# A sequence layer in eight cores: weight conversion on two engines, and a new order of transfers, statistics and transposes

## The diff under test

- `set_piece` takes the place of the first pass's branch in `set_load`. Of the four pieces of a set, 0 and 1 are converted by ScalarE (issued after the copy of product 5 in `run_set`), 2 and 3 by GpSimd. There is a fifth load buffer, and each piece number has its own.
- At the turn from the sets to the down product, `get_tile` is called for five ring tiles first; the eight transposed loads of h2 for the next pass follow one by one after ring tiles 0 to 7.
- At the seam, the eight h2 loads of pass 0 are issued in block 6 (after m = 11) and not at the start of block 7; the first weight loads come from ScalarE's queue; the five `hs_add` steps and the first two sets' pieces have other places in block 7; the last block's second-norm statistics and normalizations move into the first eight sets.
- In block 0 the statistics of the next tiles take the place of the last four evacuations, which follow the transposes; the D term of two tiles (7 and 11) goes to VectorE (`dterm_dve`).

```diff
...
@@ -314,6 +318,17 @@
                 add(i)
 
             return [lambda i=i: step(i) for i in range(len(quarters))]
+
+
+        tdv = [None]
+
+        def dterm_dve(gi, c):
+            q = slice(c * 512, (c + 1) * 512)
+            tok = DVE.do(lambda e: e.tensor_tensor(
+                TDV[:], HTM[gi % 4][:, q], DBC[:, q], ALU.mult), ln1_applied[gi], dbc_loaded, tdv[0])
+            tdv[0] = DVE.do(lambda e: e.tensor_tensor(
+                XT[gi % NX][:, q], XT[gi % NX][:, q], TDV[:], ALU.add), tok)
+            dterm_done[gi, c] = tdv[0]
 
         def tanh(b, n, mm):
             tok = ACT.do(lambda e: e.activation(
@@ -352,7 +367,7 @@
                 XT[slot][:, s * 512:(s + 1) * 512], PS[:, bank, :],
                 XT[slot][:, s * 512:(s + 1) * 512], ALU.add), mm, dterm_done[4 * b + g, s])
             bank_free[bank] = tok
-            if b > 0:
+            if 0 < b < NBLK - 1:
                 ln2_piece[b, g] = piece(2 + g, s, slot, tok)
             return tok
 
@@ -361,9 +376,9 @@
         tile_ev = {}
 
         def ln2_stats(b, g):
-            if b == 0:
+            if b in (0, NBLK - 1):
                 for c in range(4):
-                    ln2_piece[b, g] = piece(2 + g, c, g, tile_ev[g])
+                    ln2_piece[b, g] = piece(2 + g, c, (4 * b + g) % NX, tile_ev[g])
             ln2_nmr[b, g] = rsqrt(8 + g, combine(8 + g, 2 + g, ln2_piece[b, g]))
 
         def ln2_apply(b, g):
@@ -376,13 +391,13 @@
 
         def store_x1(b, g, ev):
             gi = 4 * b + g
-            x1_stored[gi] = (ACT if b == NBLK - 1 else SP).dma(
+            x1_stored[gi] = (ACT if gi > 25 else SP).dma(
                 L_X1W[gi % NX], lambda e: e.dma_start(
                     out=x1_d[gi * 128:(gi + 1) * 128, :], in_=XT[gi % NX][:]), ev)
 
         def store_h2(b, g):
             gi = 4 * b + g
-            h2_stored[gi] = (ACT if b == NBLK - 1 else SP).dma(
+            h2_stored[gi] = (ACT if gi > 25 else SP).dma(
                 L_H2W[g % 2], lambda e: e.dma_start(
                     out=h2_d[gi * 128:(gi + 1) * 128, :], in_=H2T[g % 2][:]), ln2_applied[gi])
 
...
@@ -409,13 +424,11 @@
 
 
         def lq_buf(i):
-            if i < 9:
-                return i % 3
-            if i < 4 * NSET:
-                return (3 + i - 9) % 4
-            return (i - 4 * NSET) % 3
-
-        def load_lq(i):
+            if i >= 4 * NSET:
+                return (i - 4 * NSET) % 3
+            return 4 if i % 4 == 3 and i >= 40 else i % 4
+
+        def load_lq(i, queue=None):
             if i < 4 * NSET:
                 n, k = i // 4, i % 4
                 src = (wui if n % 2 else wgi)[2 * (n // 2) + k // 2, :, (k % 2) * 1024:(k % 2 + 1) * 1024]
@@ -423,9 +436,9 @@
                 t, k = (i - 4 * NSET) // 2, i % 2
                 src = wdi[t, :, k * 1024:(k + 1) * 1024]
             bf = lq_buf(i)
-            lq_loaded[i] = SP.dma(
+            lq_loaded[i] = (queue or SP).dma(
                 L_LQ[bf], lambda e: e.dma_start(out=LQ[bf][:], in_=src), lq_user[bf],
-                *(buf_free["lqc"] if bf == 3 else buf_free["lq"]))
+                *buf_free["lq", max(bf, 2)])
 
 
         def load_next_lq(i):
@@ -435,24 +448,29 @@
                     return
 
 
+        def set_piece(n, k, engine):
+            bf, i = n % 2, 4 * n + k
+            before = {0: [3, "d2"], 1: [7], 2: [6], 3: [4, "d1"]}[k]
+            tokens = [lq_loaded[i], set_img.get(n - 2), buf_free[bf]] + [
+                prod.get((n - 2, x)) or add_tok.get((n - 2, x)) for x in before]
+            dst, src = SETW[bf][:, k, :], LQ[lq_buf(i)][:]
+            if engine is ACT:
+                slot_tok[n, k] = ACT.do(lambda e: e.activation(
+                    dst, src, AF.Identity, bias=NEGZ[:], scale=1.0), negz, *tokens)
+            else:
+                slot_tok[n, k] = POOL.do(lambda e: e.tensor_scalar(
+                    dst, src, -128.0, None, ALU.add), *tokens)
+            lq_user[lq_buf(i)] = slot_tok[n, k]
+            load_next_lq(i)
+
+
         def set_load(p, n):
             q, bf = NSET * p + n, n % 2
-            if p == 0:
-                for k in range(4):
-                    before = {0: [3, "d2"], 1: [7], 2: [6], 3: [4, "d1"]}[k]
-                    i = 4 * n + k
-                    slot_tok[q, k] = POOL.do(lambda e, k=k, i=i: e.tensor_scalar(
-                        SETW[bf][:, k, :], LQ[lq_buf(i)][:], -128.0, None, ALU.add),
-                        lq_loaded[i], *[prod.get((q - 2, x)) or add_tok.get((q - 2, x))
-                                        for x in before], set_img.get(n - 2), *buf_free[bf])
-                    lq_user[lq_buf(i)] = slot_tok[q, k]
-                    load_next_lq(i)
-            else:
-                tok = SP.dma(
-                    L_SET[bf], lambda e: e.dma_start(out=SETW[bf][:, 0:4, :], in_=gu_img[n]),
-                    set_img[n], prod.get((q - 2, 6)) if n >= 2 else None, *buf_free[bf])
-                for k in range(4):
-                    slot_tok[q, k] = tok
+            tok = SP.dma(
+                L_SET[bf], lambda e: e.dma_start(out=SETW[bf][:, 0:4, :], in_=gu_img[n]),
+                set_img[n], prod.get((q - 2, 6)) if n >= 2 else None, *buf_free[bf])
+            for k in range(4):
+                slot_tok[q, k] = tok
 
 
         def set_add(p, n):
@@ -487,8 +505,8 @@
         hs_tile = [None] * GT
 
 
-        def load_h2(p, *free):
-            for g in range(GT):
+        def load_h2(p, tiles, *free):
+            for g in tiles:
                 gi, th = GT * p + g, g // 4
                 dst = HS[:, 2 * th:2 * th + 2, :, (g % 4) * 128:(g % 4 + 1) * 128].rearrange(
                     "p s c m -> p (s c) m")
@@ -559,6 +577,9 @@
             s5 = ACT.do(lambda e: e.activation(T0[:], bk[0], AF.Copy), prod[q, 5],
                         t_user.get(2 * (n % 3)), *buf_free["t"])
             read[0] = [s5]
+            if p == 0 and n + 1 < NSET and n > 0:
+                set_piece(n + 1, 0, ACT)
+                set_piece(n + 1, 1, ACT)
             product(4)
             d = tt(T0, bk[1], T0, ALU.subtract, prod[q, 4], s5)
             read[1] = [d]
...
@@ -691,6 +713,7 @@
         su_loaded = (L_CON[2].sem, 16)
 
         dsteps = []
+        late_mm = []
 
         def dterm(n):
             for _ in range(min(n, len(dsteps))):
@@ -709,13 +732,9 @@
                         ln2_stats(0, g)
                 for t in range(4 if b > 1 else 2):
                     ln1_stats(nxt[t])
-            if not more:
-
-                load_h2(0, *[x1_stored[gi] for gi in range(22, 26)],
-                        *[ln2_applied[gi] for gi in range(22, 26)])
             for n in range(NCH):
                 if b > 1:
-                    if n == 1:
+                    if n == (4 if b == 2 else 1):
                         ln2_apply(b - 1, 3)
                     if more and n in (2, 4, 6):
                         ln1_apply(nxt[n // 2 - 1])
@@ -729,6 +748,9 @@
                             load_x(9 + n, SP)
                     if n in (2, 4, 6):
                         dterm(4)
+                        for c in range(2 if n == 4 else 4 if n == 6 else 0):
+                            if (7, c) not in dterm_done:
+                                dterm_dve(7, c)
                     if n == 6:
                         ln1_apply(nxt[0])
                 tanhs[n] = tanh(b, n, mm_b(b, n))
@@ -748,16 +770,16 @@
                     ln1_apply(nxt[t])
                 for t in range(4):
                     transpose_h1(nxt[t], SP)
-                dsteps += dterm_steps([(gi, c) for gi in (nxt if b == 1 else nxt[3:])
+                dsteps += dterm_steps([(gi, c) for gi in (nxt[:3] if b == 1 else nxt[3:])
                                        for c in range(4)])
                 for gi in ahead[:2]:
                     load_x(gi, SP)
             else:
 
-                buf_free["lq"] = [mm_b_last[b]]
-                buf_free[0] = buf_free[1] = [mm_b_last[b]]
-                for i in range(3):
-                    load_lq(i)
+                buf_free["lq", 2] = buf_free[0] = buf_free[1] = [mm_b_last[b]]
+                buf_free["lq", 3] = [dterm_done[NT - 1, 3], dterm_done[NT - 1, 2]]
+                for i in range(4):
+                    load_lq(i, ACT)
             order = [(g, s) for s in range(SL) for g in range(4)] if b == 0 else \
                     [(g, s) for g in range(4) for s in range(SL)]
             for m, (g, s) in enumerate(order):
@@ -769,55 +791,77 @@
                         SP.wait(c_cast[s + 1, i % 2])
                         load_x(i + 2, SP)
                 mm = mm_c(b, g, s, m, tanhs)
+                if b == 0 and s == SL - 1:
+
+                    ln1_stats(nxt[g])
+                    late_mm.append(mm)
+                    continue
                 ev = tile_ev[g] = evac_c(b, g, s, m, mm)
-                if b > 0 and s == 2 and g > 0:
+                if 0 < b < NBLK - 1 and s == 2 and g > 0:
```

(74 more changed lines are left out.)

## The program it belongs to

```python
def attn(x, B, C, D):                    # d_model 2048, d_state 1024
    state = jnp.tanh(jnp.einsum('bsd,nd->bsn', x, B))
    return jnp.einsum('bsn,dn->bsd', state, C) + D * x

def qlinear(x, wq, scale):               # wq: int32, 0..255
    W = (wq.astype(jnp.float32) - 128.0) * scale[:, None]
    return jnp.einsum('bsd,hd->bsh', x, W)

def ffn(x, wg, sg, wu, su, wd, sd):      # hidden 5632
    gate = silu(qlinear(x, wg, sg))
    up = qlinear(x, wu, su)
    return qlinear(gate * up, wd, sd)

x = x + attn(layernorm(x), B, C, D)      # x: (16, 2048, 2048) f32
x = x + ffn(layernorm(x), wq_gate, s_gate, wq_up, s_up, wq_down, s_down)
```

## The kernel as it stood

| | |
|---|---|
| median of 3 runs | 4172.06 us (4169.97 to 4803.97) |
| profiled execution's own time | 4168.64 us |
| its span, slowest core | 4167.1 us |
| PE busy | 3864.3 us (93%) |
| DVE / ACT / POOL busy | 1796.9 (43%) / 523.3 (13%) / 1062.5 us (25%) |
| PE in the slice 1600 to 1700 us | busy 100.00 us, 465 matmuls, clock 1.00 |
| DMA share and rate, 900 to 950 us | 0.70, 210 GB/s |
| DMA share and rate, 1300 to 1400 us | 0.94, 280 GB/s |

### Its profile

How to read it: one execution, slowest core, us unless ns; L and a number is a source line. 1 busy time by engine, 2 the same in 40 slices (tenths; PEclk the granted TensorE clock), 3 DMA queues, 4 the chain that set the end, 5 groups by cost and what they waited for, 6 DMA issues and landing times.

```text
span 4167.1 us, 48350 instructions; the slowest of 8 cores (4159.6 to 4167.1 us)
## 1 busy us (share of the span) xinstructions
PE 3864.3 (93%) x17664; PEld 1736.4 (42%) x17664; DVE 1796.9 (43%) x2688; ACT 523.3 (13%) x677; POOL 1062.5 (25%) x781
## 2 busy tenths in 40 slices
PE   6899879898859999999969999999699999999998
PEld 3344333333324444444424444444244444444443
DVE  6566455656533325555502035555310155555001
ACT  2333311111100001111100011111000011111000
POOL 5877467777731120000002000000010100000001
PEclk9899989999989999999989999999899999999999
DMA  9588766666679972222254422222433322222433
GB/s 314 162 221 218 196 208 214 214 214 215 213 179 278 304 223 81 91 89 83 81 134 141 130 93 90 91 81 91 129 119 119 123 87 91 81 91 89 155 119 104
DMA packets 261288, 620.84 MB, mean 149 GB/s; under 512 B 132928, under 2 KB 132928, under 8 KB 228160
## 3 DMA queue, kind: packets, MB, share of 16 engines
q1 hardware_dynamic: 207776, 470.89, 37.7%
q10 hardware_dynamic: 40608, 77.66, 6.1%
q0 software_dynamic: 12672, 69.21, 4.1%
HBM read 435.24 MB, written 153.09 MB: 141 GB/s over the span
## 4 chain that ended last, share of the span: by engine, by line
PE 77%; POOL 9%; issue 4%; SPq 3%; DMA 3%; DVE 2%; ACT 1%; POOLq 0%; DVEq 0%; ACTq 0%
PE PS L536 44%; PE PS L846 28%; POOL SETW L444 6%; SPq L496 3%; PE PS L343 3%; PE PS L332 2%; POOL XT L305 1%; DVE BNS L227 1%; DMA XT<-xin 1%; POOL TD L298 1%; POOL X1S L856 1%; DVE SETW L463 1%; DMA LQB<-wui 1%; DMA out<-X1S 0%; POOL RSTDT L239 0%
## 5 line engine op out<-in xcount | busy, mean ns | idle before, releaser
L536 PE MATMUL PS<-HS,SETW 128*128 128x512 f16 x9856 | 2167.1, 383 | 97.9 <-DVE X1S L543 63.1
L536 PEld LDWEIGHTS PS<-HS,SETW 128*128 128x128 f16 x9856 | 968.6, 99 | 1295.7 <-issue 163.3
L846 PE MATMUL PS<-RING,GFM 128*128 128x512 bf16 x5632 | 1225.6, 381 | 115.0 <-DMA RING<-d_img 74.4
L846 PEld LDWEIGHTS PS<-RING,GFM 128*128 128x128 bf16 x5632 | 552.5, 98 | 787.9 <-issue 130.3
L856 POOL TENSOR_TENSOR X1S<-TMP,X1S 128x512 f32<-128x512 f32 x128 | 162.1, 1302 | 2494.5 <-DVE TMP L853 2494.4
L543 DVE TENSOR_TENSOR X1S<-PS,X1S 128x512 f32<-128x512 f32 x704 | 482.8, 688 | 631.9 <-PE PS L536 569.5
L463 DVE TENSOR_TENSOR SETW<-SETW 128x1024 f16<-128x1024 f16 x616 | 429.8, 734 | 317.6 <-POOL SETW L444 185.5
L853 DVE TENSOR_TENSOR TMP<-PS,SDP 128x512 f32<-128x512 f32 x128 | 88.3, 691 | 810.0 <-PE PS L846 757.2
L559 ACT ACTIVATE X1S<-PS 128x512 f32<-128x512 f32 x176 | 104.6, 594 | 2021.4 <-DMA out<-X1S 1088.0
L343 PE MATMUL PS<-WC,SFM 128*128 128x512 bf16 x1024 | 228.2, 385 | 24.2 <-DVE XT L351 24.2
L332 PE MATMUL PS<-HFM,WB 128*128 128x512 f16 x1024 | 231.7, 389 | 20.0 <-ACT SFM L319 17.0
(11 more groups left out here) (29 smaller groups left out, 826.3 us busy)
## 6 DMA issues: line engine op xcount, KB each, us to landing
SETW<-gu_img SPq DMA_DIRECT2D x132, 1024.0 KB, 4.8
RING<-d_img SPq DMA_DIRECT2D x132, 512.0 KB, 3.5
gu_img<-SETW POOLq DMA_DIRECT2D x44, 1024.0 KB, 4.5
XT<-xin SPq DMA_DIRECT2D x32, 1024.0 KB, 10.0
X1S<-x_d ACTq DMA_DIRECT2D x128, 256.0 KB, 9.5
out<-X1S ACTq DMA_DIRECT2D x128, 256.0 KB, 5.0
LQB<-wdi SPq DMA_DIRECT2D x58, 512.0 KB, 7.1
x_d<-XT SPq DMA_DIRECT2D x28, 1024.0 KB, 9.4
```

Of the source, the lines that this page charges most:

```text
L536: tok = PE.do(lambda e, c=c: e.matmul(bk[b], SETW[n % 2][:, wa, c * 128:(c + 1) * 128], HS[:, hb, c, :], start=(fresh and c == 0), stop=(c ...
L846: tok = PE.do(lambda e, g=g, x=x, hc=hc, k=k: e.matmul(PS[:, g, :], g_view(hc, slice(g * 128, (g + 1) * 128)), RING[ring_of(k)][:, x * 512 ...
```

## A guess before measuring

TensorE waits: in the first pass GpSimd's conversions and VectorE's additions make the period, at the turns ring tiles queue behind transposes. 105 + 95 + 25 + 10 = 235 us off 4172 gives 3937 us, range 3895 to 3995.

## Measured

Faster: a run takes 5.3% less time than it did.

The ratio to the kernel before is 0.9474 (95% interval 0.9453 to 0.9496), which on 4172 us is about 3952 us. The profiled execution took 3949.35 us, its span is 3947.8 us. The median of ten executions is 4086.88 us (3945.23 to 4561.77), since in about half of them one die ran at a granted clock of 0.84 to 0.92, as also happens to the kernel before; the ratios leave those out.

The account below looks back on a forecast made before the run.

Parts of the forecast that it names:

- 105 from the first pass's sets: First pass's 44 sets: TensorE's own 12.0 us becomes the limit; 122 us to be had, 105 taken as transfers rise.
- 95 from the turns: Three turns to the down product: ring tiles asked before the transposes remove TensorE's standing, less a few waits; 95 us.
- 25 from the seam: Seam, TensorE busy 25.83 us of 50: earlier transposes and later normalization statistics give back about 25 us.
- 10 from block 1: Block 1: the reordering takes work off a full GpSimd, 10 us.
- leaves two pieces to GpSimd (5.5 us): First pass's sets: GpSimd converts two pieces, not four at 11.1 us; conversions should be done before VectorE's additions.
- estimate 1.1: First pass's sets: one piece on ScalarE takes 1.1 us, estimated from 594 ns for 512 columns.
- some 103: Three turns: TensorE's standing in all, some 103 us, plus a slow-clock restart each time.
- one transpose for each 6.9 us tile fits: Down product after a turn: with ring tiles asked first, one transposed load fits into each tile's 6.9 us.
- a few waits: First turn's down phase, already near its transfer limit: a few waits come back, leaving 95 us for the turns.
- earlier transposes ... give back about 25: Seam, VectorE held by transposes and by additions behind GpSimd: earlier transposes and later normalization statistics return about 25 us.
- the strongest way to the other side: First pass: saturated DMA delays conversions, VectorE holds TensorE 17 us a set; with turns unimproved 4270 us; slower 0.02.

## Review

### Why the saving came near the forecast, and where the forecast failed

The forecast was 235 us off 4172 (105 from the first pass's sets, 95 from the turns, 25 from the seam, 10 from block 1), with a range of 3895 to 3995 us. The saving came near it: 219.3 us between the two profiled spans, and a ratio of 0.9474 (0.9453 to 0.9496), which on 4172 us is about 3952 us. The time did not come into the range: the median of all ten executions is 4086.88 us.

Two steps of the forecast failed. The first is its base and the width of its range. 4172 us was the median of three executions, one of which had taken 4803.97 us, and the range gave nothing for that; over ten executions the kernel before has a median of 4381.97 us, 295 above the changed one. The second is the sum's terms for the seam and the first turn, told below. That the saving is as near as it is owes something to luck: the turns and the seam gave 31.1 us less than forecast, the sets and block 1 gave 17.8 us more.

**The main cause, as forecast in size: the first pass's sets, 652.4 us before and 540.7 after (-111.7, forecast 105).** Of this, 12.66 us are a stand at the seam that falls behind the first matmuls of the sets. TensorE had stood in every set since GpSimd's loop lasted 14.7 us: 10.97 of conversions, 3.14 of waiting for VectorE's sums, 0.61 of issuing the image store. With all conversions put back on GpSimd and the rest of the change kept, the stage took 659.9 us and the kernel 0.974 of before. The forecast named this loop and then went on as if the conversion time alone had to come down ("leaves two pieces to GpSimd (5.5 us)"). That step was incomplete: 10.97 us fits under TensorE's 12.04 us. With all four conversions still on GpSimd and only the image store issued from ScalarE's queue, the stage took 564.3 us and the kernel 0.9499 of before; from 715 us on, TensorE ran at its full 465 matmuls in 100 us. So most of the gain, 95.6 of 119.2 us, is to be had by taking the store and its wait out of GpSimd's order. The split of the conversions is 23.6 us better than that, all of it before 715 us. On ScalarE a piece took 1.14 us (estimate 1.1).

**The turns, -87.9 us against 95 forecast.** At the second and third turns the cause is as forecast: with the transposes put back ahead of the ring tiles these two down products took 42.2 and 39.9 us more, and stands of 39.06 and 37.64 us came back. The split among the turns was wrong, and so was the sum behind it: the three stands before the change (37.20, 36.39 and 37.97 us) are 111.6 us and not "some 103". The second and third gave 39.1 and 39.8 us, all of their stand and the slow matmuls after it: both now take 303.7 us, and the granted clock in the 100 us around the second turn had been 0.81 before.

The first turn gave 9.0 us on the slowest cores and 1.0 in the mean of the eight (342.9 to 341.9 us, while the cores of one execution lie up to 12.8 us apart), where the sum had counted on most of its 37. Putting its transposes back ahead cost as little, 3.9 us in the mean. The failed step is "one transpose for each 6.9 us tile fits", with "a few waits" at the first turn. There the DMA engines were already at 0.92 to 0.97 before, and in that stage transposes took 5 to 9 us each of the sync queue. Its transfers hold the stage, in whatever order: they come to about 308 us of DMA busy time against 303.7 of TensorE's. Spreading the transposes to every fourth tile made it 18.1 us longer (11.0 in the mean of the cores) and turned one stand into three; leaving them out made it 25.0 us shorter (28.5 in the mean), and the stand of 22.95 us became 4.08. What makes the 12.0 us that stay above TensorE's time is open.

TensorE meets this shortage at an odd place, the start of a new group of eleven ring tiles, where a new block of the output begins. It waits for VectorE to empty its banks, and VectorE is held, in program order, by the conversion of a later tile.

**The seam, -1.0 us against 25 forecast (-7.0 in the mean of the cores): the largest miss.** The failed step is "earlier transposes ... give back about 25": the sum has no term for transposes that take longer when they are asked earlier and beside other transfers. Asked 24 us sooner, they held the sync queue for 51.7 us where it had been 31.2, and ended at 507 us where they had ended at 511. VectorE has the first sum of HS in its order ahead of the next evacuations, and so it held TensorE in one stand of 26.42 us where there had been stands of 11.07, 12.44 and 12.66 us (the last of them is counted with the sets; counted here, the seam would have given 13.7 us, still short of 25). The change had also moved the first weight loads to ScalarE's queue, beside the transposes and not behind. With the weight loads alone put back on the sync queue the transposes took 40.9 us, the stand 13.96 us, and the C product of block 7 44.4 us and not 56.7 (38.9 to 44.4 over the eight cores, against 44.9 to 56.7); the kernel came to 0.944 of before. So these loads explain 10.8 of the 20.5 us by which the transposes grew. The rest stays open; among what was not put back are two tiles' stores, which the change also moved to ScalarE's queue.

The Trainium skill, on the page "DMA: Bandwidth & Descriptors", section "Issuing engines are not separate DMA queues", says that DMAs run on the same 16 engines and interleave whichever engine started them, and that issuing from several saves only the time on the sequencer. This case agrees: with 2 MB of loads issued from the second queue the transposes took 10.8 us longer than with the same loads behind them. The DMA share was 0.98 to 1.24 from 470 to 500 us; it had been 0.96 to 1.15 beside the transposes before the change too, so the share alone does not tell the two apart.

**Block 1, -21.1 us against 10 forecast.** Before, TensorE stood 10.53 and 4.69 us in the B product of block 2, behind ScalarE's tanh; both are gone. The tanh had stood in ScalarE's order behind a normalization that waited for a small result of GpSimd, which was busy with the D term:

```profile
187.68 2.09 ACT L371 ACTIVATE H2T<-XT,NMRT,RSTDT 128x2048 f16<-128x2048 f32 x1 [8.65 <-POOL NMRT L241]
...
190.40 6.05 PE L332 MATMUL PS<-HFM,WB 128*128 128x512 f16 x16 [10.53 <-ACT SFM L319]
...
201.15 12.71 PE L332 MATMUL PS<-HFM,WB 128*128 128x512 f16 x48 [4.69 <-ACT SFM L319]
```

That GpSimd was the full engine is as forecast; the term was too small by half. Another 4.1 us came from block 0's end, where the B product of block 1 starts at 103.82 us and not at 107.94. No run undid these parts one by one, so it stays open which of them did it: the statistics' new place, the D term of two tiles on VectorE, or the later place of one normalization in block 2.

**What did not happen:** the strongest way to the other side, with the DMA engines saturated by the first pass's sets. They carry 264 GB/s at a share of 0.82 from 900 to 1000 us, and from 644 us to their end at 1071 TensorE stands no more.

### What to carry to other kernels

Before work is shared between engines, write the slow loop out as a chain in one engine's program order and see which parts are work and which are a round trip. Here a store issued by an engine that did not need it took 3.75 us of GpSimd's loop in each set, and moving that one instruction gave 80% of what splitting the work gave. A transfer taken off the critical queue still has to be carried: where the DMA share is already near one, another order moves the wait to another place, as far as the next engine that keeps its program order. And a transfer on the critical path should not be given company from a second queue: here that cost 10.8 us of queue time and 12.5 us of standing. A stage of which the cores differ by ten microseconds has to be judged over all of them.

### What the runs showed of the hardware

- Eight transposes of one 128x2048 fp16 tile each held the issuing queue for 30.13 us at the second turn before the change and 41.43 at the first (31.1 to 41.4 over the cores). At the seam they held it for 30.5 to 33.4 us before, 42.0 to 52.3 us when asked earlier with 2 MB of weight loads beside them from another queue, and 34.8 to 40.9 us with these loads behind.
- A conversion of 128x1024 int32 to fp16 with a subtraction took 2.77 us on GpSimd and 1.14 us on ScalarE.
- A stand of 36.39 us cost 39.1 us and one of 37.97 us cost 39.8 (342.8 and 343.5 us to 303.7): the slow matmuls behind each add 1.8 to 2.7 us to the wait itself.
